# A selective-scan block with routed experts: the rotating frame of the scan restarts at position 512

**Trace summary.** The page is one execution under the profiler, slowest core; times in us unless marked ns, Lnnn a source line. Parts: engine busy times, 40 slices in busy tenths (PEclk is TensorE's granted clock), DMA queues, the critical chain, the costliest instruction groups (busy, mean ns, idle before and its releaser), DMA issues.

```text
span 237.1 us, 4194 instructions
## 1 busy us (share of the span) xinstructions
PE 166.8 (70%) x1059; PEld 137.1 (58%) x1060; DVE 147.0 (62%) x462; ACT 126.0 (53%) x392; POOL 138.8 (59%) x140
## 2 busy tenths in 40 slices
PE   0918499768566675660123999999999999989910
PEld 0505187257255454550122999998998888878810
DVE  3698992895999999789950244454544454444310
ACT  3494467863962554759500656566565555545500
POOL 6980264854757425714007577777777777777730
PEclk9999958797999689777555799999999999999975
DMA  4699700000039700321974523324333333334100
GB/s 124 158 313 336 226 0 1 0 3 0 1 90 164 105 0 1 110 69 66 297 173 115 151 76 112 96 84 107 102 98 89 91 110 96 89 104 108 33 4 0
DMA packets 23095, 23.13 MB, mean 98 GB/s; under 512 B 2960, under 2 KB 19526, under 8 KB 23080
## 3 DMA queue, kind: packets, MB, share of 16 engines
q1 hardware_dynamic: 19104, 12.77, 21.6%
q0 software_dynamic: 3744, 9.79, 14.8%
q10 hardware_dynamic: 232, 0.40, 0.6%
HBM read 14.54 MB, written 8.86 MB: 99 GB/s over the span
## 4 chain that ended last, share of the span: by engine, by line
DVE 26%; PE 25%; POOL 15%; issue 13%; DMA 7%; ACT 3%; POOLq 0%; DVEq 0%; SPq 0%; ACTq 0%
PE bank L892 7%; PE bank L876 7%; DVE state L1109 4%; POOL out_x L491 4%; POOL hg L486 4%; POOL hT L486 4%; DMA rows<-pay 3%; DVE st L951 3%; DVE OB L1190 3%; PE bank L755 2%; PE bank L757 2%; DVE drive L1104 2%; DMA hT<-rows,gidx_i 2%; DMA hg<-rows,gidx_i 1%; DVE gated L1122 1%
## 5 line engine op out<-in xcount | busy, mean ns | idle before, releaser
L673 ACT ACTIVATE xn<-bank,gated 128x128 f32<-128x128 f32 x156 | 44.6, 368 | 28.4 <-PE bank L876 28.4
L491 POOL DMA_INDIRECT out_x<-gated,sidx_i x39 | 40.1, 1027 | 14.4 <-issue 11.9
L892 PE MATMUL bank<-W2s,xn 128*128 x312 | 45.2, 288 | 0.0
L876 PE MATMUL bank<-gated 128*128 128x128 f32 x312 | 44.2, 287 | 0.0
L1299 DVE COPY gated<-W1s 128x516 f32 x39 | 19.3, 494 | 34.0 <-PE bank L876 20.5
L876 PEld LDWEIGHTS bank<-gated 128*128 128x128 f32 x312 | 39.5, 199 | 0.9 <-issue 0.4
L892 PEld LDWEIGHTS bank<-W2s,xn 128*128 128x128 f32 x312 | 37.7, 191 | 2.6
L486 POOL DMA_INDIRECT hg<-rows,gidx_i x20 | 19.9, 994 | 20.7 <-DMA rows<-pay 14.9
L420 POOL TENSOR_TENSOR tabs<-state,tabs 128x512 f32<-128x512 f32 x8 | 10.4, 1300 | 24.0 <-DVE state L1109 14.1
L666 ACT COPY gated<-bank 128x128 f32<-128x128 f32 x39 | 10.4, 267 | 23.9 <-PE bank L868 23.1
L486 POOL DMA_INDIRECT hT<-rows,gidx_i x19 | 18.8, 987 | 5.8 <-issue 5.2
(11 more groups left out here) (227 smaller groups left out, 316.1 us busy)
## 6 DMA issues: line engine op xcount, KB each, us to landing
rows<-pay SPq DMA_DIRECT2D x4, 1028.0 KB, 6.4
x<-in_L_attn_u SPq DMA_DIRECT2D x4, 512.0 KB, 5.4
W1s<-in_L_ffn_W SPq DMA_DIRECT2D x8, 256.0 KB, 6.2
W2s<-in_L_ffn_W SPq DMA_DIRECT2D x8, 256.0 KB, 6.0
rows<-modb SPq DMA_DIRECT2D x4, 512.0 KB, 9.9
out_x<-gated,sidx_i POOLq DMA_INDIRECT x39, 2.3
wm<-in_L_wmod ACTq DMA_DIRECT2D x1, 384.0 KB, 3.9
hg<-rows,gidx_i POOLq DMA_INDIRECT x20, 3.1
```

The costliest lines, as they stand in the source:

```text
L491: nc.gpsimd.indirect_dma_start(out_rows, bass.IndirectOffsetOnAxis(ap=sidx_i[:, j:j + 1], axis=0), outb[j % 4], None, bounds_check=NTOK - ...
L673: i = nc.scalar.activation(hid[j.mod2][:, k, :], banks[2 + j.mod2][:, k * P:(k + 1) * P], ACT.Silu, bias=w1t[j.mod2][:, DH + k:DH + k + 1])
L876: i = nc.tensor.matmul(banks[2 + j.mod2][:, k * P:(k + 1) * P], w1t[j.mod2][:, k * P:(k + 1) * P], hTt[j.mod2][:, :], start=True, stop=True)
L892: i = nc.tensor.matmul(banks[6 + j.mod2][:, 0:DM], hid[j.mod2][:, k, :], W2s[:, bass.ds(e, 1), k, :].rearrange("p o d -> p (o d)"), start= ...
```

**Starting point.**

| what | value |
|---|---|
| median of 3 runs | 237.85 us (237.51 to 239.08) |
| span of the profiled execution | 237.1 us |
| TensorE busy in the span | 166.8 us (70%) |
| VectorE busy | 147.0 us (62%) |
| ScalarE busy | 126.0 us (53%) |
| GpSimd busy | 138.8 us (59%) |
| VectorE's share of the chain that ended last | 26% |

**Task.**

```python
mod = (_silu(L0_c) @ L0_wmod).reshape(L0_c.shape[0], 6, 1, -1)
sa, ca, ga, sb, cb, gb = (mod[:, 0], mod[:, 1], mod[:, 2], mod[:, 3], mod[:, 4], mod[:, 5])
h = _layernorm(x, axis=-1) * (1 + ca) + sa
...
a = jax.lax.complex(-jnp.exp(log_neg_real), imag)
a_bar = jnp.exp(a)
b_bar = ((a_bar - 1.0) / a)[:, None] * B_mat.astype(a.dtype)
Bu = jnp.einsum('bld,nd->bln', u.astype(a.dtype), b_bar)

def step(h, x_t):
    h = h * a_bar + x_t
    return (h, h)
_, hs = jax.lax.scan(step, h0, jnp.swapaxes(Bu, 0, 1))
y = jnp.einsum('bln,dn->bld', jnp.swapaxes(hs, 0, 1), C_mat.astype(a.dtype)).real + D * u
```

**Patch.** One table of 512 angles serves both halves of a sequence. At position 512 the state is carried into a frame that starts at angle zero again: a 128x128 matrix `jump`, built from the sine and cosine of 512 angle steps, is multiplied by the last state column of the first half (`turn_back`, TensorE), VectorE copies the resulting column out of PSUM (`carry`), and the second half's scan starts from it. This is done once for each of the four sequences. GpSimd's seven angle instructions, half of the sine, half of the rotation matmuls and half of the copy to `tab2` are left out; nine column instructions for the angle of the jump are added behind the other angles. The sine and cosine of the angles and of the jump are taken by one ScalarE instruction, ahead of the decay. The orders of the prologue on ScalarE, TensorE and VectorE are changed: the rows of the modulation are copied before the first norm, the two small gate matmuls come after the projections, and VectorE takes the second sequence's statistics and the modulation's rows after the second half of the first scan. The counting matmuls of the routing, which share a PSUM bank with the jump's column, also wait for a `carry`.

```diff
         rot = sb("rot", [P, P])
-        tabs = sb("tabs", [P, 4, L])
-        tab = tabs[:, 0, :]
-        tab2 = tabs[:, 1, :]
-        z = tabs[:, 2:4, :]
+        tabs = sb("tabs", [P, 3, L])
+        tab = tabs[:, 0, 0:HALF]
+        tab2 = tabs[:, 0, HALF:L]
+        z = tabs[:, 1:3, :]
+        jump = sb("jump", [P, P])
+        carry = sb("carry", [P, 1])
         c_in = sb("c_in", [NG, DM])
         scT = sb("scT", [P, NG])
...
@@ -381,20 +386,6 @@
             nc.gpsimd.memset(ones_b[:, :], 1.0).then_inc(consts, 1)
 
 
-            pool.wait_ge(theta_ready, 1)
-            a, b, t = ang[:, HALF:L], ang2[:, HALF:L], steps[:, HALF:L]
-
-            def then(ins):
-                pool.wait_ge(pool_step, step(ins))
-
-            then(nc.gpsimd.tensor_scalar(a, t, col(F1), quarter[:, :], ALU.mult, ALU.add))
-            then(nc.gpsimd.tensor_scalar(b, a, ROUND, -ROUND, ALU.add, ALU.add))
-            then(nc.gpsimd.tensor_tensor(a, a, b, ALU.subtract))
-            then(nc.gpsimd.tensor_scalar(b, t, col(F2), None, ALU.mult))
-            then(nc.gpsimd.tensor_tensor(a, a, b, ALU.add))
-            then(nc.gpsimd.tensor_scalar(b, a, ROUND, -ROUND, ALU.add, ALU.add))
-            nc.gpsimd.tensor_tensor(a, a, b, ALU.subtract).then_inc(tab_ang_pool, 1)
-
             def residual(g):
                 pool.wait_ge(xn_ready, 2 * g + 2)
...
@@ -516,6 +507,9 @@
             act.wait_ge(setT, 1)
             nc.scalar.activation(scT[:, :], banks[6][:, 0:NG], ACT.Silu).then_inc(sc_ready, 1)
 
+            act.wait_ge(theta_ready, 1)
+            nc.scalar.activation(cols[:, SN:SN + 4], cols[:, F_:F_ + 4], ACT.Sin, scale=SIN_SCALE).then_inc(cossin, 1)
+
             act.wait_ge(ln_r_in, 32)
             nc.scalar.activation(col(EE), ln_r[:, :], ACT.Exp).then_inc(decay_e, 1)
...
@@ -595,27 +589,20 @@
                     nc.scalar.activation(hg[:, g % 2, t, :], hg_bank(g, t // 2)[:, o:o + GW], ACT.Copy,
                                          scale=sm3[:, g % 2, 6, t:t + 1]).then_inc(hg_ready, 1)
 
+            step(nc.scalar.activation(warm[:, NG:NG + 1], eps[:, :], ACT.Sqrt))
+            act.wait_ge(modr_ps, 1)
+            nc.scalar.activation(modr[:, 2:6, :], banks[4][0:NG, :].rearrange("p (k d) -> p k d", d=DM),
+                                 ACT.Copy).then_inc(modr_copied, 1)
             std_1(0)
             norm1(0)
-            act.wait_ge(modr_ps, 1)
-            for lo, n in ((0, 4), (4, 2)):
-                nc.scalar.activation(modr[:, lo:lo + n, :], banks[lo // 4][0:NG, 0:n * DM].rearrange("p (k d) -> p k d", d=DM),
-                                     ACT.Copy).then_inc(modr_copied, 1)
-            act.wait_ge(theta_ready, 1)
-            nc.scalar.activation(col(SN), col(F_), ACT.Sin, scale=SIN_SCALE).then_inc(cossin, 1)
-            nc.scalar.activation(col(CS), col(FQ), ACT.Sin, scale=SIN_SCALE).then_inc(cossin, 1)
             act.wait_ge(setT, 4)
             nc.scalar.activation(BT[:, :], banks[5][:, 0:P], ACT.Copy).then_inc(BT_ready, 1)
             act.wait_ge(modT_ready, 1)
             modulate1(0)
-            for h, done in enumerate((tab_ang, tab_ang_pool)):
-                act.wait_ge(done, 1)
-                nc.scalar.activation(tab[:, h * HALF:(h + 1) * HALF], ang[:, h * HALF:(h + 1) * HALF], ACT.Sin,
-                                     scale=SIN_SCALE).then_inc(tab_ready, 1)
+            act.wait_ge(tab_ang, 1)
+            nc.scalar.activation(tab, ang[:, 0:HALF], ACT.Sin, scale=SIN_SCALE).then_inc(tab_ready, 1)
             act.wait_ge(tab2_ps, 1)
-            for h in range(2):
-                nc.scalar.activation(tab2[:, h * HALF:(h + 1) * HALF], banks[3 + h][:, :],
-                                     ACT.Copy).then_inc(tab2_ready, 1)
+            nc.scalar.activation(tab2, banks[3][:, :], ACT.Copy).then_inc(tab2_ready, 1)
             step(nc.scalar.activation(warm[:, NG:NG + 1], eps[:, :], ACT.Sqrt))
 
...
@@ -704,22 +691,14 @@
                 i = nc.tensor.matmul(banks[7][:, k * NG:(k + 1) * NG], wm[:, k * DM:(k + 1) * DM], scT[:, :],
                                      start=True, stop=True)
             i.then_inc(modT_ps, 1)
-            for lo, n in ((0, 4), (4, 2)):
-                i = nc.tensor.matmul(banks[lo // 4][0:NG, 0:n * DM], scT[:, :], wm[:, lo * DM:(lo + n) * DM],
-                                     start=True, stop=True)
-            i.then_inc(modr_ps, 1)
+            nc.tensor.matmul(banks[4][0:NG, :], scT[:, :], wm[:, 2 * DM:6 * DM],
+                             start=True, stop=True).then_inc(modr_ps, 1)
             pe.wait_ge(ssm_in, 16 * 5)
...
-            pe.wait_ge(small_in, 1)
-            nc.tensor.matmul(banks[7][:, 64:64 + NG * NE], ones[:, :], sbw[:, :, :].rearrange("p g e -> p (g e)"),
-                             start=True, stop=True)
-            nc.tensor.matmul(banks[7][:, 128:128 + NG * NE], cent[:, :], wgp[:, :, :].rearrange("p g e -> p (g e)"),
-                             start=True, stop=True).then_inc(small_ps, 1)
 
             def turn1(g):
...
@@ -744,6 +723,12 @@
                         pe.wait_ge(drive_ready, 2 * g + h)
                     nc.tensor.matmul(bh_bank[:, :], BT[:, :], hT[:, g % 2, h * HALF:(h + 1) * HALF],
                                      start=True, stop=True).then_inc(bh_ready, 1)
+
+            def turn_back(g):
+
+                pe.wait_ge(state_ready, 2 * g + 1)
+                nc.tensor.matmul(jump_col, jump[:, :], state[:, HALF - 1:HALF],
+                                 start=True, stop=True).then_inc(jump_ps, 1)
 
             def mix(g):
...
@@ -790,6 +775,7 @@
             def count(g):
 
                 pe.wait_ge(oh_ready, g + 1)
+                pe.wait_ge(carry_ready, min(g + 3, NG))
                 w = TPG * NE
                 nc.tensor.matmul(rank_bank[:, g * w:(g + 1) * w], upper[:, :],
...
@@ -800,17 +786,20 @@
                                          ohsum[:, g, :, TPG], start=True, stop=True)
                 i.then_inc(rank_ps, 1)
 
-            pe.wait_ge(modr_copied, 2)
             turn1(0)
             pe.wait_ge(BT_ready, 1)
             project(0, halves=(0,))
             pe.wait_ge(rot_ready, 1)
-            for h in range(2):
-                pe.wait_ge(tab_ready, h + 1)
-                i = nc.tensor.matmul(banks[3 + h][:, :], rot[:, :], tab[:, h * HALF:(h + 1) * HALF],
-                                     start=True, stop=True)
-            i.then_inc(tab2_ps, 1)
+            pe.wait_ge(tab_ready, 1)
+            nc.tensor.matmul(banks[3][:, :], rot[:, :], tab, start=True, stop=True).then_inc(tab2_ps, 1)
             project(0, halves=(1,))
+            pe.wait_ge(small_in, 1)
+            nc.tensor.matmul(banks[7][:, 64:64 + NG * NE], ones[:, :], sbw[:, :, :].rearrange("p g e -> p (g e)"),
+                             start=True, stop=True)
+            nc.tensor.matmul(banks[7][:, 128:128 + NG * NE], cent[:, :], wgp[:, :, :].rearrange("p g e -> p (g e)"),
+                             start=True, stop=True).then_inc(small_ps, 1)
+            pe.wait_ge(jump_ready, 1)
+            turn_back(0)
 
             pe.wait_ge(modr_ready, 2)
...
@@ -830,6 +819,8 @@
                 if r == 0:
                     mix(0)
                     pe.wait_ge(modb_copied, 2)
+                if there(r) and r > 0:
+                    turn_back(r)
                 if there(r + 1):
                     turn1(r + 1)
...
@@ -997,7 +988,25 @@
                 step(V.tensor_scalar(col(RQ2), col(RQ), -ROUND, -0.25, ALU.add, ALU.add))
                 after()
                 step(V.tensor_tensor(col(F2), col(F_), col(F1), ALU.subtract))
-                V.tensor_tensor(col(FQ), col(F_), col(RQ2), ALU.subtract).then_inc(theta_ready, 1)
+                step(V.tensor_tensor(col(FQ), col(F_), col(RQ2), ALU.subtract))
+
+                step(V.tensor_scalar(col(T1), col(F1), float(HALF), ROUND, ALU.mult, ALU.add))
+                after()
+                step(V.tensor_scalar(col(T2), col(T1), -ROUND, None, ALU.add))
+                after()
+                step(V.scalar_tensor_tensor(col(T1), col(F1), float(HALF), col(T2), ALU.mult, ALU.subtract))
+                after()
+                step(V.scalar_tensor_tensor(col(T1), col(F2), float(HALF), col(T1), ALU.mult, ALU.add))
+                after()
+                step(V.tensor_scalar(col(T2), col(T1), ROUND, -ROUND, ALU.add, ALU.add))
+                after()
+                step(V.tensor_tensor(col(FS), col(T1), col(T2), ALU.subtract))
+                after()
+                step(V.tensor_scalar(col(T2), col(FS), 0.25, ROUND, ALU.add, ALU.add))
+                after()
+                step(V.tensor_scalar(col(T2), col(T2), -ROUND, -0.25, ALU.add, ALU.add))
+                after()
+                V.tensor_tensor(col(FC), col(FS), col(T2), ALU.subtract).then_inc(theta_ready, 1)
 
             def table_angles():
...
@@ -1055,13 +1064,23 @@
                 V.scalar_tensor_tensor(rot[:, :], swap[:, :], col(WIM), rot[:, :],
```

(46 more changed lines are left out.)

**Effect.** The kernel now needs 1.3% more time.

The changed kernel takes 239.53 us (median of 20 runs, 238.46 to 241.39); the kernel before took 237.67 us in the 20 runs beside it. The comparison of the runs gives a ratio of 1.0134 with a 95% interval of 1.0109 to 1.016. The plain medians lie only 1.86 us apart, a ratio of 1.008. Why the two figures differ that much isn't explained here; both say slower. The span of the profiled execution is 238.6 us.

A forecast was written before the change was run, and what follows sets the result against it. The prediction took VectorE to set the prologue's end and to lead in rounds 1 to 3. It summed 237.85 - 1.4 (earlier first broadcast) + 0.6 (carries) to about 237.0 us, range 234.8 to 238.8.

The forecast's parts named there:

- The table angles: VectorE's angle work in the prologue: without GpSimd's angle work beside it, 2.4 us less.
- The nine new column steps: Prologue: the nine new angle columns hide behind the wait for the first x.
- The first drive: First half's drive on VectorE in the prologue: near 19.2 us in place of 23.49, 4.3 us earlier.
- The second table load: Prologue, behind the first norm: the sine needs a second table load, 1.28 us.
- The jump matmuls and the count's wait: On TensorE: the jump matmuls and the count's new wait fall into its slack.
- the way in which the time might end at 240.0 us: Rounds: jump matmul ahead of the transposes and count's wait hold back mixing 1 us in each of three, 3.0 more.
- it begins near 28.2 in place of 29.61: TensorE's first broadcast, ahead of the first mixing: 1.4 us earlier; mixing, norm and second projection move by the same.
- the jump matrix, put at 0.8 us: VectorE in the prologue: building the jump matrix ahead of the modulation rows spends 0.8 us of the earlier drive.
- the forecast gain of 1.4: Prologue: the first broadcast and the work behind it come 1.4 us earlier, taken off the kernel's time.
- The carry: VectorE between drive and scan, rounds 1 to 3: PSUM copy 0.17 us, about 0.2 with the wait, 0.6 in all.

**Why the prediction was wrong.**

The prediction said 237.0 us (234.8 to 238.8), a little faster; the kernel takes 239.53, slower by a ratio of 1.0134 (1.0109 to 1.016).

**The main cause.** The new order of VectorE's work puts the modulation rows behind the second half of the first scan. TensorE's first broadcast, which spreads these rows over the partitions, and the first mixing behind it wait for them. The rows end at 29.75 us although the scan starts 3.65 us earlier, so the earlier scan brings nothing, and TensorE stands idle for 5.76 us, from 24.05 us on, in place of 3.35. The broadcast and the bias rows then run at a granted clock of 0.50, and from the broadcast's start to the end of the first mixing it is 9.77 us in place of 8.8. With the rows alone put back ahead of the jump matrix the broadcast started at 26.13 in place of 29.81 us and the kernel took 237.57 us, as long as the kernel before (ratio 1.0005). With the rows left late and TensorE fed throwaway matmuls during the wait it took 237.41 us. The new order alone, put into the kernel before, made that 243.48 us, a ratio of 1.0198.

**What held.**

- The table angles run without GpSimd beside them in 3.7 us (12.52 to 16.22) instead of 5.9, 2.2 us less where 2.4 was forecast. The forecast was read from a step that took 1.37 us while GpSimd ran and 0.43 us "alone". The second reading was wrong: that step (15.37 us) started in a gap between two GpSimd instructions, one over at 15.33 us and the next from 15.42. In the changed kernel the step takes 0.43 us with GpSimd idle, so the conclusion stands.
- The nine new column steps hide: the statistics of the first x start right behind them, at 7.28 us, and before they started at 7.79 after 1.93 us of waiting for x.
- The first drive was forecast at 19.2 us. It came at 19.84 here, at 19.24 with the modulation rows put back and at 19.37 with TensorE fed. The terms that the forecast prices, 2.4 us less and 1.28 more, don't by themselves give the 4.3 us that it took off. The second table load of 1.28 us stands in front of it as forecast.
- The jump matmuls and the count's wait show no cost in the rounds. The second sequence's mixing starts 3.07 us later than before (52.97 against 49.90), since the jump matmul holds back the transposes. But in the kernel before its second half waited 2.19 us for GpSimd's multiply, and the delay goes mostly into this wait. With the rows put back and the restart in place it took 17.80 us from round 0's gated multiplies (VectorE's work behind the mixing) to round 1's, against 19.08 and 17.77 in two traces of the kernel before, and 35.65 from there to round 3's, against 35.92 and 35.80. The prediction named this delay as the way in which the time might end at 240.0 us. That this lies near the measured 239.53 is chance, since the delay isn't what happened.

**What failed: "it begins near 28.2 in place of 29.61, ... and the mixing, norm and second projection behind it move by the same".** Both halves are wrong.

- The broadcast began at 29.81, 1.6 us after the forecast (whose own terms, 4.3 us less and 0.8 and 2.2 more, give 28.3). Of this 1.0 us is the jump matrix, put at 0.8 us and measured at 1.78 (21.83 to 23.61), because one VectorE step of it took 1.32 us. That step lies over GpSimd's first state multiply (21.88 to 23.14 us), which the earlier scan had moved there; a step of the modulation rows meets the second multiply and takes 1.34. In the kernel before one step of the rows met a multiply (1.23 us), and the sum had room for one such meeting only. With the modulation rows put ahead of the jump matrix only one of their steps met a multiply (1.34 us), and the step of the jump matrix took 0.27. The remaining 0.6 us is the first drive's.
- What follows the broadcast doesn't take a fixed time. The sum carried the durations of the kernel before over, though the change lengthens the idle time ahead of them. From the broadcast's start to the end of the mixing it is 9.77 us against 8.81 and 8.84, and this alone would have used up two thirds of the forecast gain of 1.4. The other traces agree: it was 10.09 us behind 5.82 us of idle time (the new order alone) and 10.22 us behind 4.53 us with 0.38 us of work in them (the rows put back); with most of the wait filled it was 5.59 us in the kernel before and 7.24 in the changed one.

The stretched steps end just behind the multiplies that they meet: the step of the jump matrix at 23.23 us, GpSimd's multiply at 23.14; the step of the modulation rows at 28.45, the multiply at 28.30; and with TensorE fed the jump matrix's step at 22.75, the multiply at 22.67. What holds them up isn't shown.

On the clock, the mean of 0.59 in the changed kernel's first mixing is made up of 0.50 up to 38.50 us and 0.98 from there to 39.58. That the idle time has a part in it is shown by the runs with TensorE fed, whose broadcast and bias rows ran at 1.00, against 0.50 in the changed kernel and 0.51 and 0.69 in the kernel before. What sets the clock beyond that isn't shown.

**A term that was mis-sized.** The carry was put at 0.2 us in each of rounds 1 to 3, 0.6 in all. VectorE's rows of round 1 of the changed kernel:

```profile
51.75 0.68 DVE L1121 TENSOR_TENSOR drive<-bank,tabs 128x512 f32<-128x512 f32 x1
52.35 0.15 DVE L1124 COPY carry<-bank 128x1 f32<-128x1 f32 x1
52.53 1.28 DVE L1130 TENSOR_TENSOR_SCAN state<-cols,carry,drive 128x512 f32<-128x512 f32 x1
```

The copy starts before the drive has ended. The scan comes 0.78 us after the drive's start; in the kernel before, without a carry, it came 0.72 us after it (50.62 and 51.34). So a carry costs 0.06 us here.

**What stays open.** The two traces of the kernel before have spans of 237.1 and 235.7 us, the changed kernel's 238.6. Against the second, 1.57 of the 2.9 us lie ahead of round 0's gated multiplies, 0.73 in the stretch from there to round 1's, where the granted clock was 0.72 against 0.81, 0.10 from there to round 3's and 1.33 in the expert stage, which took 113.81 against 112.48 us; the routing between them took 0.83 less. The expert stage took 112.5 to 113.8 us in all seven traces, with no clear split between kernels with and without the restart. Part of this is that the traced execution of the changed kernel was a long one: the median span of its 20 runs is 237.5 us, and that of the kernel before 235.9 and 236.2 in the two sets of runs beside the experiments. Of these 1.3 to 1.6 us the prologue's 1.15 to 1.57 are nearly all. Why the comparison of the runs says 1.0134 is not explained.

The kernel with the rows put back reaches round 0's gated multiplies at 38.30 us, 1.65 to 2.07 us earlier than the kernel before, but its ratio is 1.0005 (0.997 to 1.004). The kernel before with TensorE fed reaches them at 38.73 us, and its ratio is 0.9913 (0.9884 to 0.9942). So, as far as one trace of each tells, something in the change other than the late rows may still cost about 0.9%, some 2 us. The traces don't show it in the rounds: behind round 3's gated multiplies, routing and experts took 143.35 us with the rows put back and 143.02 in the kernel before with TensorE fed, against 141.73 and 142.18 in the kernel before. What it is was not found.

**What to carry to other kernels.**

Before you book an earlier start as a gain, find the work that the next engine waits for last, and ask whether the reordering moved that work too: here one small group of row operations, queued behind work that nobody was waiting for, cancelled 3.65 us. When a reordering lengthens TensorE's wait, don't carry the old durations of the matmuls behind it over; look at the granted clock that traces show behind such waits, and cost what follows at it (here 0.50 behind 5.76 us of idle time, 0.51 and 0.69 behind 3.39 and 3.35). When an engine gets faster, look at what it now triggers on its neighbour, since the two may meet at a place where they didn't in the old order (here a VectorE step of 0.27 us took 1.32 beside GpSimd's multiply).

**What the runs showed of the hardware that was not expected.**

- One VectorE step on a 128x128 fp32 tile took 0.27 us alone (with the modulation rows put back) and 1.32 us when it started 0.03 us after a 1.26 us multiply on GpSimd had.
- The granted clock in the first mixing differs between executions and isn't settled by the idle time alone. With 3.06 of 3.93 us of its wait filled it stayed at 1.00 for the whole mixing in the kernel before (3.67 us); in the changed kernel, with 5.62 of 6.15 us filled, it was 1.00 up to the mixing and then a mean of 0.68 in it (5.30 us). Only one execution of each was traced.
- Thirteen throwaway matmuls in a wait of 3.35 us made the kernel before faster, ratio 0.9913 (0.9884 to 0.9942), without any change to what the rest of the kernel does.
